# Two load queues, and adds shared between VectorE and GpSimd, at the end of a mixture-of-experts block

## The edit

ScalarE's queue issues the loads of the second results, while SP's issues those of the first. GpSimd adds tiles 1, 3 and 5, VectorE tiles 7, 0, 2, 4 and 6, in these orders; the tile from PSUM is completed by VectorE ahead of tile 4 (before: ahead of tile 2). SP stores the tiles in the same order as before, 0 to 7.

```diff
+POOL_TILES, DVE_TILES = (1, 3, 5), (TILES - 1, 0, 2, 4, 6)
 # SP
             for t in (TILES - 1, *range(TILES - 1)):
-                for i in range(TOPK):
-                    first = i * TOKENS + t * TILE
-                    sp.dma_start(part_end[i][t], d["parts"][first:first + TILE, :].rearrange("(p s) c -> p (s c)", s=SUBS))\
-                        .then_inc(parts_loaded[t], 16)
+                sp.dma_start(part_end[0][t], result_rows(0, t)).then_inc(parts_loaded[t], 16)
...
             for t in range(TILES - 1):
-                sp.wait_ge(both_added, t + 2)
+                if t in POOL_TILES:
+                    sp.wait_ge(pool_both_added, POOL_TILES.index(t) + 1)
+                else:
+                    sp.wait_ge(both_added, DVE_TILES.index(t) + 1)
                 store_out(t, base_end[t])
 # ScalarE
             evict_z(GROUPS - 1)
+            for i in range(2):
+                act.wait_ge(sent[i], 16 * SUBS * ((SLOTS + 1 - i) // 2))
+            for t in (TILES - 1, *range(TILES - 1)):
+                act.dma_start(part_end[1][t], result_rows(1, t)).then_inc(parts_loaded[t], 16)
 # VectorE
-            for t in range(TILES - 1):
-                if t == 2:
+            for t in DVE_TILES[1:]:
+                if t == DVE_TILES[3]:
                     dve.wait_ge(both_added, 1)
 # GpSimd
+            pool.wait_ge(base_loaded, 16 * STORED)
+            pool.wait_ge(base_ready, TILES - LAST)
+            for n, t in enumerate(POOL_TILES):
+                pool.wait_ge(parts_loaded[t], 16 * TOPK)
+                nc.gpsimd.tensor_tensor(part_end[0][t], part_end[0][t], part_end[1][t], ALU.add).then_inc(pool_first_added, 1)
+                pool.wait_ge(pool_first_added, n + 1)
+                nc.gpsimd.tensor_tensor(base_end[t], base_end[t], part_end[0][t], ALU.add).then_inc(pool_both_added, 1)
```

More of the change, by code:

```diff
@@ L289, in build @@
         first_added, both_added, last_added = sem("first_added"), sem("both_added"), sem("last_added")
+        pool_first_added, pool_both_added = sem("pool_first_added"), sem("pool_both_added")
         out_stored = sem("out_stored")
@@ L333, in x_buffer, with result_rows @@
             return tile_of(i) % 2 if tile_of(i) < EARLY else tile_of(i) - TILES
+        def result_rows(i, t):
+            first = i * TOKENS + t * TILE
+            return d["parts"][first:first + TILE, :].rearrange("(p s) c -> p (s c)", s=SUBS)
         def up_bank(g):
@@ L1168, in add_parts @@
                 dve.wait_ge(parts_loaded[t], 16 * TOPK)
-                n = (t + 1) % TILES
+                n = DVE_TILES.index(t)
                 nc.vector.tensor_tensor(part_end[0][t], part_end[0][t], part_end[1][t], ALU.add).then_inc(first_added, 1)
```

## The program it belongs to

```python
x = x + conv(layernorm(x))             # windowed attention, 16 heads of 8
t = layernorm(x)                       # [4096, 128]
shared = sum(gelu(t @ sw1[n].T + sb1[n]) @ sw2[n].T + sb2[n] for n in range(2))
top_v, top_i = top_k(softmax(t @ gate_w.T + gate_b), 2)
routed = sum(top_v[:, i] * expert(top_i[:, i], t) for i in range(2))
out = x + shared + routed
```

## The kernel as it stood

| what | before |
|---|---|
| median of 3 runs | 531.5 us (530.14 to 537.84) |
| profiled execution, its own time | 532.35 us |
| its span in the profile | 530.5 us |
| PE, VectorE (DVE), ScalarE (ACT), GpSimd (POOL) busy | 87%, 78%, 61%, 49% |
| DMA moved | 87.96 MB, mean 166 GB/s |
| last two of 40 slices, DMA | 146 and 354 GB/s |
| median time from issue to landing, stores to `out` | 4.1 us |

### Its profile

How to read it: one execution, slowest core, us unless ns; L and a number is a source line. 1 busy time by engine, 2 the same in 40 slices (tenths; PEclk the granted TensorE clock), 3 DMA queues, 4 the chain that set the end, 5 groups by cost and what they waited for, 6 DMA issues and landing times.

```text
span 530.5 us, 12345 instructions
## 1 busy us (share of the span) xinstructions
PE 460.6 (87%) x4635; PEld 334.4 (63%) x4635; DVE 411.3 (78%) x852; ACT 324.3 (61%) x481; POOL 258.7 (49%) x265
## 2 busy tenths in 40 slices
PE   8698889998989989988777769999989999999940
PEld 7456455665656655654545557788877877878830
DVE  2458798997988979989766565588878888888636
ACT  1226367798898898862536648866656666666730
POOL 5533332356276274385735626006656666665630
PEclk9879998999999999989868969999999999999995
DMA  5542507118037055072825113818977878786149
GB/s 175 199 148 92 190 2 270 51 46 300 21 106 280 1 167 198 1 271 95 299 87 191 41 47 124 236 39 274 285 204 245 244 240 243 230 246 206 41 146 354
DMA packets 52235, 87.96 MB, mean 166 GB/s; under 512 B 21536, under 2 KB 33568, under 8 KB 48096
## 3 DMA queue, kind: packets, MB, share of 16 engines
q1 hardware_dynamic: 47184, 76.42, 44.9%
q0 software_dynamic: 4992, 10.76, 5.4%
HBM read 64.87 MB, written 43.22 MB: 204 GB/s over the span
## 4 chain that ended last, share of the span: by engine, by line
PE 56%; DVE 12%; ACT 10%; DMA 9%; issue 6%; POOL 4%; SPq 1%; POOLq 0%; ACTq 0%; DVEq 0%
PE scores_ps L507 7%; DMA bias_now<-bias_r_dram 6%; PE s_ps L550 4%; PE up_ps L607 4%; POOL tokens_dram L1301 3%; PE up_ps L608 3%; PE up_ps L609 3%; PE misc_ps L529 3%; PE z_ps L607 3%; PE tr_ps L518 3%; PE up_ps L661 3%; PE z_ps L609 3%; ACT k_masked L822 2%; PE z_ps L608 2%; PE misc_ps L535 2%
## 5 line engine op out<-in xcount | busy, mean ns | idle before, releaser
L1322 POOL DMA_INDIRECT parts_dram<-k_masked,meta x92 | 95.0, 1032 | 85.2 <-DVE k_masked L1156 63.9
L1128 DVE TENSOR_TENSOR m_lo<-m,m_hi 128x512 fp32r<-128x512 f32 x156 | 107.8, 694 | 19.5 <-ACT m_hi L852 16.3
L1301 POOL DMA_INDIRECT tokens_dram<-rows,idx x64 | 63.9, 998 | 34.9 <-issue 18.1
L855 ACT ACTIVATE m<-up_ps,bias_now 128x512 f32<-128x512 f32 x46 | 31.7, 689 | 45.9 <-PE up_ps L609 44.6
L507 PE MATMUL scores_ps<-k_masked,q_rot 32*64 32x256 f32 x512 | 47.1, 440 | 13.7 <-DVE probs L1009 6.9
L1119 DVE CAST m_hi<-m 128x512 fp32r<-128x512 f32 x92 | 39.4, 428 | 18.9 <-ACT m L855 15.1
L816 ACT COPY probsT<-tr_ps 128x512 f32<-128x512 f32 x32 | 18.8, 588 | 54.1 <-PE tr_ps L518 42.6
L850 ACT ACTIVATE m<-up_ps,biases 128x512 f32<-128x512 f32 x52 | 36.1, 694 | 22.2 <-PE up_ps L609 21.7
L1005 DVE TENSOR_REDUCE smax<-scores_ps 128x16 f32<-128x1024 f32 x32 | 39.0, 1220 | 10.2 <-PE scores_ps L507 10.1
L1009 DVE TENSOR_TENSOR probs<-scores_ps,smax 128x1024 f32<-128x1024 f32 x32 | 39.2, 1225 | 1.1
L1015 DVE RECIPROCAL rinvT<-misc_ps 128x128 f32<-128x128 f32 x32 | 30.5, 953 | 10.8 <-PE misc_ps L535 10.8
(11 more groups left out here) (185 smaller groups left out, 1243.3 us busy)
## 6 DMA issues: line engine op xcount, KB each, us to landing
w_now<-w_parts_dram SPq DMA_DIRECT2D x23, 1024.0 KB
tokens_dram<-pattern_dram SPq DMA_DIRECT2D x71, 288.0 KB
w_parts_dram<-w_now SPq DMA_DIRECT2D x16, 512.0 KB
k_masked<-tokens_dram SPq DMA_DIRECT2D x23, 256.0 KB, 4.0
raw<-w_dram SPq DMA_DIRECT2D x20, 256.0 KB, 5.2
x_in<-x_dram SPq DMA_DIRECT2D x8, 256.0 KB, 2.7
v_spread<-parts_dram SPq DMA_DIRECT2D x8, 256.0 KB, 5.3
out_dram<-probs SPq DMA_DIRECT2D x8, 256.0 KB, 4.1
```

The lines of the kernel that those rows point to most:

```text
L855: nc.scalar.activation(m[g % M_RING][:], up_bank(g), ACT.Gelu, bias=b1).then_inc(gelu_done, 1)
L1128: nc.vector.tensor_tensor(m_lo[g % RING][:], m[g % M_RING][:], m_hi[g % RING][:].bitcast(F32), ALU.subtract).then_inc(lo_ready, 1)
L1301: nc.gpsimd.indirect_dma_start(out=d["tokens"], out_offset=bass.IndirectOffsetOnAxis(ap=idx[t % 2][:, i, s:s + 1], axis=0), in_=rows[t % 2 ...
L1322: nc.gpsimd.indirect_dma_start(out=d["parts"], out_offset=bass.IndirectOffsetOnAxis(ap=meta[j % META_RING][:, s, 1:2].bitcast(U32), axis=0 ...
```

## Timing with the edit

Change in run time: +1.0%.

The changed kernel takes 537.1 us (median of 10, 536.52 to 538.9) against 531.48 us before (median of 10): ratio 1.0104, interval 1.0079 to 1.0130. It is 5.6 us slower. The profiled span grew from 530.5 to 535.7 us, and all of that is in the closing stretch: the last scatter lands at 510.72 us before and at 510.68 after.

A forecast was written before the change was run, and what follows sets the result against it. The prediction took mostly the DMA engines to bound the closing stretch: 1.2 us gained by two load queues, partly given back through GpSimd's slower adds and late stores, 0.8 us net, so 531.5 becomes 530.7 us, range 528.3 to 533.2.

The forecast's parts named there:

- the argument for it: Whole kernel: even the slower rival, about 534.5 us, and the best case, some 1.5 us faster, stay within 2%; chance 0.96.
- the prediction's first: Closing stretch: a chain from the last scatter's landing at 510.7 us through loads and VectorE's adds to the last store.
- the transfers fill the stretch: From about 519 to 529 us DMA engines are full; taking three tiles from VectorE frees about 4 us that transfers fill.
- the price of sharing: Closing adds: 1.47 us on GpSimd against VectorE's 0.69, about 2.9 us a tile; late stores give back some gain.
- The prediction's rival: Closing stretch: GpSimd's adds stretch to about 2 us, three stores queue, about 534.5 us; within 2%, no chance of its own.
- The forecast of 1.2 us from fuller DMA engines: From 513 to 519 us: two load queues raise some 317 GB/s to 400, ending the traffic 1.2 us sooner.

## Looking back

### Why the prediction was wrong

It forecast 530.7 us, 0.8 us faster; the kernel took 537.1 us, 5.6 us slower. The time did stay within 2%, to which it gave 0.96, but the sign and the range (528.3 to 533.2) were wrong. That it stayed within 2% was partly luck: the argument for it knew nothing of the 8.25 us behind GpSimd's last add, of which 4.7 us showed; 2% is 10.6 us.

**The main cause.** GpSimd's program closes with a DRAIN, an instruction at the end of each engine's program, that ends about 8.25 us after GpSimd's last piece of work, whatever that was, and the kernel ends only when all engines have closed. Before, that last piece was a scatter ending at 509.5 us; the DRAIN ended at 517.7, hidden under loads, adds and stores that ran to 530. With the change GpSimd adds until 527.25, the DRAIN ends at 535.5 and the span at 535.7. SP, with the last store landed, was done at 530.6 and waited 5.0 us. Three runs show it. The changed kernel with the old single load queue still took 537.17 us (ratio to the kernel before 1.0104, interval 1.0061 to 1.0147), which clears the second queue. The old kernel with one 0.10 us memset on GpSimd behind the last add took 536.62 us (1.0085, 1.0033 to 1.0137), with no shared add and no second queue. The changed kernel with one tile on GpSimd instead of three, so that its last add ended at 519.3 us, took 531.44 us (0.9993, 0.9953 to 1.0033). Of the 5.2 us by which the span grew, 4.7 are this (the end at 535.7, where SP's branch at 530.6 and the 0.4 us that it had to the end before would give 531.0), and 0.5 are SP being done later, hardly more than the 0.4 us by which that varied between two traces with the same loads, adds and stores.

**The step that failed** is the prediction's first: that the closing stretch is a chain "to the last store". It summed what delays that store and took an engine's last work to end with its last instruction. The term that it left out was in the trace of before: GpSimd's DRAIN at the end of the program, 14.2 us long, ending at 517.7, 8.25 us behind the last scatter. GpSimd's time there was priced by its adds alone, as if it were free up to the last store; it was free only up to about 8 us ahead of the end.

**The adds.** That the transfers fill the stretch, so that taking adds from VectorE frees little, was right as far as it went. What went wrong is the price of sharing. The prediction had 1.47 us for a GpSimd add and left VectorE's at 0.69, and so had GpSimd done with its three tiles near 519.5, 522.5 and 525.5. Beside each other the adds took 1.59 to 1.71 us on GpSimd and mostly 1.63 on VectorE. GpSimd's tiles ended at 520.57, 523.91 and 527.25, and VectorE, with six adds fewer, ended 1.05 us later than before (527.79 against 526.74). By the trace they take turns: a VectorE add begun at 519.48 ends at 521.11, 0.54 us after the GpSimd add it overlapped ended at 520.57, and the next GpSimd add ends 1.13 us after that. So it goes on to the end, 0.54 to 0.56 and 1.12 to 1.13 us: two adds each 1.67 us, where VectorE alone, before, did two in 1.33. An add whose one operand came from PSUM took 0.68 us in the middle of a GpSimd add. The Trainium skill, "SBUF — State Buffer", section "SBUF: two separate sides", says that VectorE with two SBUF inputs and a GpSimd instruction that reads SBUF take a shared pair of ports by exclusive lock, each for its whole instruction. The trace agrees: 1.63 against 0.69 us with two SBUF inputs, 0.68 with one. The prediction's rival, GpSimd's adds stretched to 2 us with the last stores queueing behind them, gave 534.5 us. It was right that the adds stretch and the stores wait, but that made SP only 0.5 us later; the rest was the DRAIN.

**The second queue.** The forecast of 1.2 us from fuller DMA engines was right in the rate and not in the gain: from 513 to 519 us they moved 398 GB/s against 317 before, as forecast. With the second queue alone SP was done 18.8 us after its first load, against 19.4 before, 0.6 us sooner, little more than the 0.4 us between traces. The time, 532.61 us (0.9988 to 1.0083), can't tell that from nothing. In the full change it was lost to late adds: the DMA engines fell to 176 GB/s from 527 to 529 us, waiting for the last stores.

**What stays open.** What GpSimd does in the 8.25 us isn't settled; no run changed it. In all six traces, behind scatters, adds and a memset alike, it was 8.24 to 8.26 us. What the second queue and the slowed adds are worth without the DRAIN, some 0.6 us sooner and some 1.1 us later (with one queue and shared adds SP was done 20.5 us after its first load), rests on one trace each.

### What to carry to other kernels

Before work is moved to an idle engine near the end, look at the instructions that close the program on every engine: an engine's last work plus its DRAIN must end before the last store has landed, and for GpSimd here that was 8.25 us. These adds, 128x512 fp32 with both inputs in SBUF, gained nothing from being split between VectorE and GpSimd, for the two took turns; the add with one input in PSUM ran beside GpSimd's at its usual 0.68 us. Where a chain of waits stops short of the end of the span, and a stretch with no busy engine and no DMA follows, as 531.0 to 535.7 us here, look at the close of the program first.

### What the runs showed of the hardware

GpSimd's DRAIN at the end ended 8.24 to 8.26 us behind its last work in all six traces, while VectorE's ended with its last add (526.2 + 1.67 = 527.8 in the kernel after). VectorE and GpSimd adds with both inputs in SBUF took turns, two each 1.67 us. SP's wait for the DRAIN was put down to PE in the list of SP's waits (5.0 us), though PE had been idle for 20 us; the instructions of the closing line named the right engine.
